# First loads from two queues in a new order, and the experts' tables laid across partitions

**Profiler page.** How to read it: one execution, slowest core, us unless ns; L and a number is a source line. 1 busy time by engine, 2 the same in 40 slices (tenths; PEclk the granted TensorE clock), 3 DMA queues, 4 the chain that set the end, 5 groups by cost and what they waited for, 6 DMA issues and landing times. The chain is left out here.

```text
span 1231.7 us, 27265 instructions
## 1 busy us (share of the span) xinstructions
PE 1197.1 (97%) x8180; PEld 1054.4 (86%) x8180; DVE 890.6 (72%) x1352; ACT 709.1 (58%) x1185; POOL 451.9 (37%) x716
## 2 busy tenths in 40 slices
PE   7889999999999999999999999999998999999898
PEld 7778888888888888888888888899998999999787
DVE  7956676767777766776677677777776888887575
ACT  4345555555555555555555555666666777766353
POOL 5541132223213233332343333233223566767222
PEclk9899999999999999999999999999998999999999
DMA  5132444444444444444444444566682555453122
GB/s 147 66 129 103 163 169 149 142 156 162 160 163 169 160 141 157 155 158 162 168 168 140 157 149 155 167 215 218 211 241 79 185 189 168 175 179 103 28 54 66
DMA packets 57139, 185.48 MB, mean 151 GB/s; under 512 B 6368, under 2 KB 29152, under 8 KB 57056
## 3 DMA queue, kind: packets, MB, share of 16 engines
q1 hardware_dynamic: 57056, 184.45, 44.7%
HBM read 177.09 MB, written 7.34 MB: 150 GB/s over the span
## 5 line engine op out<-in xcount | busy, mean ns | idle before, releaser
L735 PE MATMUL bank<-xg,whl 128*128 128x256 f32 (+1 forms) x736 | 222.6, 303 | 3.8 <-POOL xg L1445 3.6
L737 PE MATMUL bank<-xg,whl 128*128 128x256 f32 (+1 forms) x736 | 221.1, 300 | 0.0
L736 PE MATMUL bank<-xg,whl 128*128 128x256 f32 (+1 forms) x736 | 221.0, 300 | 0.0
L735 PE MATMUL bank<-ahl,whl 128*128 128x256 f32 (+1 forms) x608 | 207.8, 342 | 8.5 <-DVE ahl L518 5.7
L957 POOL TENSOR_TENSOR acc<-acc,y 128x128 f32 x168 | 105.3, 627 | 274.6 <-DVE y L1265 201.8
L737 PE MATMUL bank<-ahl,whl 128*128 128x256 f32 (+1 forms) x608 | 202.4, 333 | 0.0
L736 PE MATMUL bank<-ahl,whl 128*128 128x256 f32 (+1 forms) x608 | 201.9, 332 | 0.0
L1137 ACT ACTIVATE ahl<-bank 128x512 fp32r<-128x512 f32 x136 | 81.6, 600 | 156.7 <-DVE bank L1218 156.7
L1218 DVE TENSOR_TENSOR bank<-bank,gel 128x512 f32<-128x512 f32 x136 | 94.9, 698 | 77.2 <-ACT gel L1131 38.8
L735 PEld LDWEIGHTS bank<-xg,whl 128*128 128x128 f32 x736 | 138.6, 188 | 12.2 <-issue 5.9
L736 PEld LDWEIGHTS bank<-xg,whl 128*128 128x128 f32 x736 | 138.7, 189 | 5.9
(11 more groups left out here) (192 smaller groups left out, 2782.6 us busy)
## 6 DMA issues: line engine op xcount, KB each, us to landing
raw<-in_w SPq DMA_DIRECT2D x208, 768.0 KB, 4.4
acc<-in_x SPq DMA_DIRECT2D x8, 512.0 KB, 3.7
parts<-w_parts SPq DMA_DIRECT2D x16, 256.0 KB, 5.5
out<-gel SPq DMA_DIRECT2D x24, 128.0 KB, 2.4
stage<-in_weight SPq DMA_DIRECT2D x16, 128.0 KB, 3.8
stage<-in_mask SPq DMA_DIRECT2D x16, 128.0 KB, 4.0
w_parts<-stage SPq DMA_DIRECT2D x32, 64.0 KB, 3.6
w_parts<-last SPq DMA_DIRECT2D x16, 64.0 KB, 3.9
```

What stands on the lines that cost most here:

```text
L735: mm(out, w_lo, x_hi, start=start, stop=False, **kw)
L736: mm(out, w_hi, x_lo, start=False, stop=False, **kw)
L737: return mm(out, w_hi, x_hi, start=False, stop=stop, **kw)
```

**Starting point.**

| | before |
|---|---|
| median of three runs (lowest to highest) | 1231.69 us (1230.74 to 1233.67) |
| the profiled execution's own time | 1233.43 us |
| its span in the profile | 1231.7 us |
| busy share of PE / DVE / ACT / POOL | 97% / 72% / 58% / 37% |
| mean DMA rate | 151 GB/s |

**Computes.**

```python
def reference(x, cond, ...):                  # x (64, 64, 256), cond (64, 8)
    # layer 0: base matrix plus low-rank update weighted by cond
    h = einsum('btc,erc->bter', x, As)
    x = x + (x @ W_base.T + b_base + 2.0 * einsum('bter,eor,be->bto', h, Bs, cond))
    # layer 1: top 2 of 8 experts per batch, plus a shared one
    w, sel = top_k(softmax(cond), 2);  w = w / w.sum(-1)
    x = x + shared_mlp(x) + sum_over_chosen(w * mlp(x, expert))
    # layer 2: one expert per batch, argmax of cond
    x = x + silu_mlp(x, argmax(cond))
    # layer 3: a matrix mixed per batch from 8 masked matrices
    return x + einsum('bnt,bot->bno', x, einsum('bg,got->bot', cond, weight * mask)) + bias
```

**Modification.** The first loads are issued from two engines: SP issues the first tile of tokens, cond, the second tile and the small tables; ACT issues the first weights in three pieces, A, W, B. VectorE and ScalarE split the first tile and A first; TensorE runs the first two low-rank products before it waits for W and B. The eight steps of the top-two probabilities move from the start into `counts`. The tables of the experts, built before on one partition with a block to each stretch of 24 (or 8) numbers, are built with a block on each partition in `places` (33 and 22 partitions); two small matmuls turn them into a row. Four copies of the weights by slot move from VectorE to ScalarE.

```diff
+    W0_PIECES = (slice(A_OFF, A_OFF + D), slice(W_OFF, W_OFF + CH), slice(B_OFF, B_OFF + D))
...
         def _(sp):
+            load_tile(0, s_x0)
             sp.dma_start(cnd, d["cond"]).then_inc(s_cond, 16)
-            sp.dma_start(w0[:, CH:], d["w0"][:, CH:]).then_inc(s_w0[1], 16)
+            load_tile(1, s_x)
...
-            load_x(0)
-            sp.dma_start(w0[:, :CH], d["w0"][:, :CH]).then_inc(s_w0[0], 16)
...
-            dve.wait_ge(s_exp, 1)
-            step(nc.vector.reduce_sum(prob[:, 0:1], ex, AX_X))
...          # the eight steps, now at the head of counts()
+            tile_in(0)
+            for n, o in enumerate(W0_PIECES):
+                dve.wait_ge(s_w0hi, n + 1)
+                nc.vector.tensor_tensor(whl[:, 1, 1, o], w0[:, o], whl[:, 1, 0, o].bitcast(F32),
                                         ALU.subtract).then_inc(s_w0lo, 1)
+                if n == 0:
+                    tile_in(1)
...
             def sizes():
...
+                for k in range(2):
+                    step(nc.vector.tensor_tensor(starts[:, 0:1], starts[:, 0:1], starts[:, 1 + k:2 + k], ALU.min))
...
             def places():
...
+                for a, n, n_e in ((0, n_routed, LEVELS * NE), (1, N_TOP1, NE)):
+                    first_slot = starts[0:n, 3 * a:3 * a + 1]
+                    if a == 0:
+                        step(nc.vector.scalar_tensor_tensor(ended[0:n, 0:n_e], run[0:n, 1, a, 0:n_e], first_slot,
+                                                            level_of[0:n, 0:n_e], ALU.is_le, ALU.mult))
+                    else:
+                        step(nc.vector.tensor_scalar(ended[0:n, 0:n_e], run[0:n, 1, a, 0:n_e], first_slot,
+                                                     None, ALU.is_le))
+                    step(nc.vector.reduce_sum(n_ended[0:n, a:a + 1], ended[0:n, 0:n_e], AX_X))
...
-            def experts():
...
             def slots():
...
+                for a, dst, n in ((0, mem["eblk1"][:, N_SHARED:], n_routed), (1, mem["eblk2"][:, :], N_TOP1)):
+                    step(nc.vector.tensor_scalar(dst, b7[0:1, 320 + 64 * a:320 + 64 * a + n], float(NE - 1),
+                                                 None, ALU.min))
...
-            between = (counts, sizes, None, places, experts, slots)
+            between = (counts, sizes, None, places, None, slots)
...
         def _(se):
+            for n, o in enumerate(W0_PIECES):
+                se.dma_start(w0[:, o], d["w0"][:, o]).then_inc(s_w0[n], 16)
...          # then tile 0, A, tile 1, W, B, and only then the exponential
+            def weights_out():
...          # four copies from bank 6, between the pairs 5 and 6
...
         def _(pe):
...
             inner(0, 0)
-            pe.wait_ge(s_w0lo, 2)
...          # in pair 0, behind inner(1):
+                    if isinstance(t, int) and t == 0:
+                        pe.wait_ge(s_w0lo, 3)
...
+            for a, n in ((0, n_routed), (1, N_TOP1)):
+                last = mm(b7[0:1, 320 + 64 * a:320 + 64 * a + n], n_ended[0:n, a:a + 1], ident[0:n, 0:n],
+                          start=True, stop=True)
```

More of the change, by code:

```diff
@@ L238, in layer0 @@
     W_OFF, A_OFF, B_OFF = 0, CH, CH + D
+    W0_PIECES = (slice(A_OFF, A_OFF + D), slice(W_OFF, W_OFF + CH), slice(B_OFF, B_OFF + D))
     hs = [mem["y"][:, u * BT:(u + 1) * BT] for u in range(2)]
     hshl = [ahl[:, u, :, 0:BT] for u in range(2)]
-    ps_h, ps_y, b7 = banks[0:2], banks[2:4], banks[7]
+    ps_h, ps_y, b6, b7 = banks[0:2], banks[2:4], banks[6], banks[7]
     w0 = mem["gel"][:, :, :].rearrange("p u w -> p (u w)")
@@ L270, in layer0 @@
     hot = rb(NB, 3, NE)
-    level_of = rb(1, LEVELS * NE)
+    level_of = rb(P, LEVELS * NE)
     iota_e = rb(NB, NE)
@@ L289, in layer0 @@
     n_routed = N_EBLK1 - N_SHARED
[L290 to L293, removed]
+    starts = rb(P, 4)
+    ended = rb(P, LEVELS * NE)
+    n_ended = rb(P, 2)
     yrep = rb(P, NB)
@@ L301, in layer0 @@
     s_small = sem("s_small")
-    s_w0 = [sem(f"s_w0_{b}") for b in range(2)]
+    s_w0 = [sem(f"s_w0_{b}") for b in range(3)]
+    s_x0 = sem("s_x0")
     s_route = sem("s_route")
@@ L325, in _, with load_tile @@
         def _(sp):
+            def load_tile(t, done):
+                sp.dma_start(acc[:, t * BLK:(t + 1) * BLK, :, :].rearrange("p b k t -> p (b k t)"),
+                             d["x"][:, t * BLK:(t + 1) * BLK, :, :].rearrange("p b k t -> p (b k t)"))\
+                    .then_inc(done, 16)
+            load_tile(0, s_x0)
             sp.dma_start(cnd, d["cond"]).then_inc(s_cond, 16)
-            sp.dma_start(w0[:, CH:], d["w0"][:, CH:]).then_inc(s_w0[1], 16)
+            load_tile(1, s_x)
             def load_x(i):
@@ L360, in _ @@
             iotas = ((iota_e, [[1, NE]], 0, 0), (iota_b, [[0, P]], 0, 1), (iota_s, [[1, ROUTED1]], 0, 0),
-                     (starts2, [[BLK, N_TOP1]], 0, 0), (starts1[:, 0:four], [[EIGHT, N_EIGHT]], 0, 0),
-                     (starts1[:, four:pair], [[BLK, N_FOUR]], SLOT4 - NB, 0),
-                     (starts1[:, pair:], [[PAIR, N_PAIR]], SLOT2 - NB, 0),
+                     (starts[:, 0:1], [[0, 1]], 0, EIGHT), (starts[:, 3:4], [[0, 1]], 0, BLK),
+                     (starts[:, 1:2], [[0, 1]], SLOT4 - NB - BLK * four, BLK),
+                     (starts[:, 2:3], [[0, 1]], SLOT2 - NB - PAIR * pair, PAIR),
                      (mem["bslot1"][:, 0:NB], [[1, NB]], 0, 0),
@@ L485, in tile_in @@
                                         ALU.subtract).then_inc(s_x0lo, 1)
[L488 to L491, removed]
+            tile_in(0)
+            for n, o in enumerate(W0_PIECES):
+                dve.wait_ge(s_w0hi, n + 1)
+                nc.vector.tensor_tensor(whl[:, 1, 1, o], w0[:, o], whl[:, 1, 0, o].bitcast(F32),
                                         ALU.subtract).then_inc(s_w0lo, 1)
-                tile_in(1 - b)
+                if n == 0:
+                    tile_in(1)
             dve.wait_ge(s_small, mark["small"])
@@ L525, in counts @@
             def counts():
+                dve.wait_ge(s_exp, 1)
+                step(nc.vector.reduce_sum(prob[:, 0:1], ex, AX_X))
+                step(nc.vector.reciprocal(prob[:, 1:2], prob[:, 0:1]))
+                step(nc.vector.tensor_scalar(prob[:, 2:4], ex[:, 0:2], prob[:, 1:2], None, ALU.mult))
+                step(nc.vector.tensor_tensor(prob[:, 4:5], prob[:, 2:3], prob[:, 3:4], ALU.add))
+                step(nc.vector.reciprocal(prob[:, 5:6], prob[:, 4:5]))
+                step(nc.vector.tensor_scalar(prob[:, 6:8], prob[:, 2:4], prob[:, 5:6], None, ALU.mult))
+                step(nc.vector.tensor_scalar(prob[:, 8:10], prob[:, 6:8], 1.0 - 1.0 / 12, None, ALU.mult))
+                step(nc.vector.scalar_tensor_tensor(prob[:, 10:12], prob[:, 6:8], 1.0 / 12, prob[:, 8:10],
+                                                    ALU.mult, ALU.add))
                 for k in range(2):
@@ L555, in places @@
                                                  hpos[:, k, 0:1], None, ALU.is_equal))
-                mark["onehot"] = steps[0]
-            def experts():
[L560 to L570, removed]
+                for a, n, n_e in ((0, n_routed, LEVELS * NE), (1, N_TOP1, NE)):
[7 more added lines that the diff above has]
+                    step(nc.vector.reduce_sum(n_ended[0:n, a:a + 1], ended[0:n, 0:n_e], AX_X))
@@ L572, in slots @@
+                mark["onehot"] = steps[0]
             def slots():
                 dve.wait_ge(s_sel, 2)
[L575 to L580, removed]
@@ L581, in slots @@
-                step(nc.vector.tensor_copy(mem["wslot2"][:, :], b7[:, 320:320 + SLOTS2]))
-                step(nc.vector.tensor_copy(mem["bslot2"][:, :], b7[0:1, 416:416 + SLOTS2]))
+                for a, dst, n in ((0, mem["eblk1"][:, N_SHARED:], n_routed), (1, mem["eblk2"][:, :], N_TOP1)):
+                    step(nc.vector.tensor_scalar(dst, b7[0:1, 320 + 64 * a:320 + 64 * a + n], float(NE - 1),
+                                                 None, ALU.min))
+                step(nc.vector.tensor_copy(mem["bslot1"][:, NB:], b7[0:1, 0:ROUTED1]))
@@ L583, in slots @@
+                step(nc.vector.tensor_copy(mem["bslot2"][:, :], b7[0:1, 160:160 + SLOTS2]))
                 assert steps[0] == N_ROUTE
-            between = (counts, sizes, None, places, experts, slots)
+            between = (counts, sizes, None, places, None, slots)
             for i, routing in enumerate(between):
@@ L608, in _, with tile_in @@
         def _(se):
+            for n, o in enumerate(W0_PIECES):
+                se.dma_start(w0[:, o], d["w0"][:, o]).then_inc(s_w0[n], 16)
+            def tile_in(t, done, n):
+                se.wait_ge(done, 16 * n)
+                se.activation(xhl[:, ds(t * BLK, BLK), 0:KD, :], acc[:, ds(t * BLK, BLK), :, :],
+                              ACT.Copy).then_inc(s_x0hi, 1)
+            tile_in(0, s_x0, 1)
+            for n, o in enumerate(W0_PIECES):
+                se.wait_ge(s_w0[n], 16)
```

(34 more changed lines are left out.)

**Effect.** New time over old: 1.0022, so close to no change.

| | before | after |
|---|---|---|
| median of 12 runs (lowest to highest) | 1232.12 us (1230.64 to 1233.67) | 1234.66 us (1233.21 to 1236.14) |
| ratio to before, 95% interval | | 1.0022 (1.0014 to 1.0030) |
| the profiled execution's own time / span | 1233.43 / 1231.7 us | 1234.67 / 1232.9 us |
| busy share of PE / DVE / ACT / POOL | 97 / 72 / 58 / 37% | 97 / 72 / 57 / 36% |
| start of the first matmul of the next block | 71.32 us | 73.64 us |

The kernel is slower by 0.22%, about 2.5 us. The difference stands in the first layer: the next block's first matmul starts 2.32 us later (73.64 - 71.32). Behind it the two profiled executions need 1160.4 and 1159.3 us (span less that start).

A forecast was written before the change was run, and what follows sets the result against it. TensorE was taken to set the pace in the first 71 us, only while VectorE delivers in time. Terms -0.5 + 1.5 + 1 gave about 2 us lost, less 1 us for sooner recovery: 1232.7 us, range 1227.5 to 1236.

The forecast's parts named there:

- the band of 0.2%: Whole kernel: time within 0.2% of before, chance 0.47; faster by over 0.2% had 0.25, slower by over 0.2% 0.28.
- the eight probability steps in the burst behind the first tile pair: In `counts`, VectorE already busy 3.74 of 4 us, so no slack for the moved steps: about 1.5 us lost.
- The start: Before the first token matmul: moving the steps allows about 1.65 us, the later condition table leaves 0.3 to 0.8 gained.
- The third burst: In `places`, four more small VectorE steps, some waiting beside GpSimd's splits, later splits meeting less of GpSimd: about 1 us lost.
- The tables of the experts: VectorE saves nearly all of 5.1 us, but TensorE, busy at half clock, did not wait: close to nothing gained.
- The microsecond taken off the sum: After the stall in `places`: the lighter VectorE may recover sooner, so 1 us less lost.
- the strongest way to the other side: After the stall in `places`: TensorE leaves stall and half clock sooner, some 3.5 us come back, time 1228.5 us.
- The sum without this term: Start, `counts`, `places` and experts' tables together: -0.5 + 1.5 + 1, about 2 us lost.
- the two burst terms: The losses forecast in `counts`, about 1.5 us, and in `places`, about 1 us.

The follow-up runs named there:

- both edits undone: The changed kernel with the condition table issued first and the eight probability steps moved ahead of the first pair: 1232.55 us, ratio 1.0001.

**Why the prediction was right, and where its terms were not.**

The time was forecast at 1232.7 us, 1.0 over the 1231.69 known for before, in a range of 1227.5 to 1236; measured were 1234.66 against 1232.12. It lay in the range and on the forecast side, just outside the band of 0.2% that was given the best chance (ratio 1.0022, interval 1.0014 to 1.0030).

- **Main cause: the eight probability steps in the burst behind the first tile pair.** VectorE had no slack there, the prediction said, and so about 1.5 us would be lost. This mechanism was right, and it makes about 1.5 of the 2.5 us lost (worked out below): the stand of TensorE grew by 1.74 us (0.99 to 2.73). With the steps ahead of the first pair the stand was 0.75 us and the kernel took 1233.11 us in place of 1234.66; with the steps run twice in the burst it took 1237.17. Putting the steps there in the kernel before, and nothing else, gave a loss that is not clear of noise (ratio 1.0008, interval 0.9999 to 1.0017).
- **The half clock, which the prediction did not count here.** Behind that stand TensorE was at 1.2 GHz for 3.4 us, about 1.5 us lost at the place. But behind the third burst it was so for 3.4 us in the changed kernel and for 6.8 us in the kernel before, so the first layer held 6.8 us of it in both traces, and it does not explain the 2.32 us between them. The other runs agree in the main: at a mean granted clock of 0.993 the kernel before took 1232.41 us (mean of 19 runs in the rounds of the experiments, the highest 1233.44) and the changed kernel 1234.86 (mean of 8, the lowest 1234.51). Over all runs the mean granted clock was a little lower with the change (0.9927 against 0.9937), so a smaller part of the loss may still be half clock; how much is not shown. Nor has it a fixed price: with the steps moved alone in the kernel before, the stand was 2.64 us and the clock stayed at 2.4 GHz behind it.
- **The start.** The step that failed is the gain of 0.3 to 0.8 us from a condition table that lands 0.7 to 1.2 us later. The table reached VectorE 2.66 us later, and the first token matmul came 1.11 us later, not 0.3 to 0.8 earlier. With the table issued first again, the tokens landed 2 us later and the first token matmul came at 8.35 us: the order only chooses which of the loads is late. That moving the eight steps away would free about 1.65 us at the start was wrong too: with them moved in the kernel before and nothing else changed, the first token matmul came at 7.79 us, held by the tokens. Of the 1.11 us not all is the change: with the first loads as before, three executions show it at 7.39, 7.79 and 7.95 us.
- **The third burst.** About 1 us was to be lost to four added steps beside GpSimd's splits, as later splits would meet less of GpSimd. One step waited, for 1.16 us; the four with their gaps held VectorE for 1.8 us. But the low part that TensorE waited for then took 0.41 us where it had taken 1.51 beside the splits. So the stand grew by 0.72 us, while the 0.64 us stand behind it went away: the mechanism was right, the loss smaller. The Trainium skill, page SBUF — State Buffer, in its account of who interferes with whom, says that VectorE and GpSimd share a pair of ports, and that a VectorE instruction that needs the pair and one of GpSimd exclude each other: one holds it for its whole length while the other blocks. The trace agrees in the slowing, though it does not show ports: one-hot steps took 1.25 us each (3.74 for three) beside splits of 1.33 us (9.34 for seven), where a like step on 128 numbers took 0.30 in the first burst with GpSimd idle.
- **The tables of the experts.** The 5.1 us that they save on VectorE were to bring close to nothing, as TensorE was at half clock and busy beside them. No run contradicts it: with that part alone in the kernel before the ratio was 1.0004 (0.9994 to 1.0013), four added steps at the third burst included.
- **The microsecond taken off the sum**, because a lighter VectorE might let TensorE recover sooner, is not settled. In the traces 2.4 us of the 3.5 named for the strongest way to the other side did come back behind the third burst, where the half clock lasted 3.4 us in place of 6.8. But kernels with the same lighter tables showed either length there: 3.4 us in the changed kernel, with the tables alone and with both edits undone; 6.8 us with the condition table first, with the steps ahead of the first pair and with the steps run twice. The 1228.5 us given for that way leaves out the 2 us lost ahead of it (1231.69 + 2 - 3.5 is 1230.2). The sum without this term, 2 us lost, is near the 2.5 measured partly by luck: a start gain of 0.5 us was forecast where 1.1 us were lost, and the two burst terms came to 1.74 us and to less than 1.

What stays open: how much of the 2.5 us belongs to the new order of the first loads. With the steps in the burst the ratio was 1.0022, with the condition table first 1.0014; with the steps ahead of the first pair 1.0010, with the table first as well 1.0001. So the steps cost 0.0012 or 0.0013, about 1.5 us, whichever order the loads have, and the order 0.0008 or 0.0009, about 1 us. Each ratio is uncertain by 0.0009, so the smaller share is not clear of noise, and no trace shows its way: with the table first the first token matmul came only 0.15 us earlier.

**What to carry to other kernels.**

Move small dependent steps to where their engine waits for the bottleneck, not to where it already holds the bottleneck up: in this kernel the same eight steps cost about 1.5 us less ahead of the first pair than behind it. A saving on another engine is worth no more than the wait that it ends: 5.1 us taken off VectorE beside a busy TensorE moved nothing that could be measured. When the first loads all share the memory queues, ask of a new order which load becomes the late one.

**What the runs showed of the hardware that was not expected.**

- The length of a stand does not settle what the clock does behind it. Behind the first pair a stand of 2.73 us was followed by 3.4 us of half clock, one of 2.64 us by none. Behind the third burst the half clock lasted 3.4 us after stands of 4.54, 5.31 and 5.34 us, and 6.8 us after 3.82, 4.56 and 5.33 us. Executions of one kernel differ along with the clock: of the kernel before, seven runs with a mean granted clock of 0.996 averaged 1230.48 us, 19 with 0.993 1232.41 and two with 0.991 1234.29. So a difference of a microsecond or two between two single executions can be this alone.
- At the start the granted clock reads 1.00 while the matmuls run at the slow pace: in the changed kernel their starts are 0.21 us apart until 12.07 us and 0.12 after it. In three traces with the first loads as before the change the pace rose at 11.25, 13.10 and 13.66 us. The Trainium skill, page TensorE: Matmul & The Clock Gate, in its part on the clock gate, says that the default state is the throttled one; the matmul durations agree with that, the column of the granted clock does not show it.
- A load of 2 KB took 4.1 us to land when it was issued 0.46 us after a load of 256 KB and beside the weights, 2.3 us when it was issued first with the weights beside it, and 1.9 us when it was first in the kernel before.
